# Graph attention by group sums: another order on TensorE and GpSimd, and other queues for loads and stores

**Profile.** One profiled execution on the slowest core, in us unless ns is written; L12 is line 12 of the kernel. 1 busy time (PEld: TensorE's weight loads), 2 busy tenths in 40 slices (PEclk: granted clock), 3 DMA queues, 4 the chain that ended last, 5 costly groups with the idle time before them and its releaser, 6 DMA issues. The chain is left out here.

```text
span 914.8 us, 14617 instructions
## 1 busy us (share of the span) xinstructions
PE 747.2 (82%) x4982; PEld 575.3 (63%) x4982; DVE 527.5 (58%) x1109; ACT 418.5 (46%) x689; POOL 170.5 (19%) x240
## 2 busy tenths in 40 slices
PE   4988556666666666757999999999999999999894
PEld 2653233444434433433698896898788989988783
DVE  7558584444444444443544226543788787888855
ACT  4225224333333334552744336421676666667640
POOL 7232573333333321030000000040000000000013
PEclk9999767776776777787999999999999999999998
DMA  8643755333333332646000010447667767767314
GB/s 267 143 92 56 113 140 148 104 104 90 92 102 114 99 96 91 202 153 242 0 1 1 1 70 0 139 155 278 228 223 236 228 230 236 239 226 247 123 40 146
DMA packets 104156, 125.63 MB, mean 137 GB/s; under 512 B 32401, under 2 KB 70059, under 8 KB 103563
## 3 DMA queue, kind: packets, MB, share of 16 engines
q1 hardware_dynamic: 96955, 115.06, 40.2%
q0 software_dynamic: 5600, 6.54, 3.3%
q10 hardware_dynamic: 1520, 3.01, 1.5%
HBM read 94.91 MB, written 29.67 MB: 136 GB/s over the span
## 5 line engine op out<-in xcount | busy, mean ns | idle before, releaser
L1047 PE MATMUL ps<-onehot,group_weights 128*32 128x314 bf16 x1272 | 85.3, 434 | 90.5 <-POOL group_weights L929 50.2
L1047 PEld LDWEIGHTS ps<-onehot,group_weights 128*32 128x32 bf16 x1272 | 47.1, 130 | 119.5 <-issue 60.2
L2153 PE MATMUL ps<-xT,w_hi 128*128 128x480 f32 (+7 forms) x512 | 110.5, 337 | 2.2 <-DVE hT L1972 2.2
L2153 PEld LDWEIGHTS ps<-xT,w_hi 128*128 128x128 f32 x512 | 82.1, 189 | 9.4 <-DVE hT L1972 4.0
L1009 ACT ACTIVATE exponents<-ps,small 126x628 f32<-126x628 f32 x40 | 31.4, 784 | 117.7 <-DVE small L961 117.7
L1958 DVE TENSOR_TENSOR w_lo<-weights_far,w_hi 128x1024 fp32r<-128x1024 f32 x64 | 78.0, 1219 | 2.5 <-ACT w_hi L2068 2.2
L948 DVE TENSOR_SCALAR onehot<-iota_h,windows 128x628 bf16<-128x628 f16 x212 | 75.9, 421 | 4.2 <-PE ps L1047 4.0
L961 DVE TENSOR_REDUCE small<-ps 126x1 f32<-126x628 f32 x40 | 32.3, 807 | 76.2 <-PE ps L1057 76.2
L929 POOL TENSOR_TENSOR group_weights<-windows,mask 128x288 bf16<-128x288 bf16 x53 | 49.3, 937 | 137.5 <-DVE mask L952 137.2
L2155 PE MATMUL ps<-xT,w_lo 128*128 128x240 f32 (+7 forms) x512 | 74.5, 268 | 0.0
L2155 PEld LDWEIGHTS ps<-xT,w_lo 128*128 128x128 f32 x512 | 73.5, 190 | 1.6
(11 more groups left out here) (309 smaller groups left out, 1582.4 us busy)
## 6 DMA issues: line engine op xcount, KB each, us to landing
weights_far<-in_L_ffn_w SPq DMA_DIRECT2D x64, 512.0 KB, 5.6
sums_scratch<-sums_out SPq DMA_DIRECT2D x53, 314.0 KB
weights_near<-in_L_ffn_w SPq DMA_DIRECT2D x32, 512.0 KB, 3.5
sums_in<-sums_scratch SPq DMA_DIRECT2D x40, 309.1 KB
weights_near<-in_L_gnn_W SPq DMA_DIRECT2D x4, 1024.0 KB, 6.3
weights_near<-in_L_ffn_sw SPq DMA_DIRECT2D x8, 512.0 KB, 5.3
weights_near<-in_L_gnn_Wqkv SPq DMA_DIRECT2D x3, 1024.0 KB, 7.9
weights_ff<-in_L_gnn_W SPq DMA_DIRECT2D x1, 3072.0 KB, 13.3
```

Source lines behind the costliest of these rows:

```text
L1047: last = pe.matmul(psW(w)[r, a, :], R[w % 3][:, j, :, part], onehot[w % 3][:, j, a * SH:(a + 1) * SH], start=part == 0, stop=part == 2)
L2153: pe.matmul(both(bank, cap), w[u % 2][0][:, c, cut], xT(r)[:, c, :, :], start=c == 0, stop=False)
```

**Timings so far.**

| | us |
|---|---|
| median of three runs | 917.2 (914.74 to 920.23) |
| the profiled execution | 916.49 |
| its span in the trace | 914.8 |
| TensorE's matmuls busy | 747.2 (82%) |
| VectorE / ScalarE / GpSimd busy | 527.5 / 418.5 / 170.5 |
| 240 to 260 us: TensorE / VectorE / ScalarE / GpSimd busy of 20 us | 13.84 / 7.06 / 6.94 / 7.49 |
| the same stretch: granted TensorE clock, as a share of full speed | 0.70 |
| 380 to 400 us (units without blocks): granted clock | 1.00 |
| sums of one block on TensorE (24 matmuls) | 1.76 or 1.00 |
| issue of one block's store, by SyncE | 0.33 to 0.35 where alone |
| issue of one block's four loads, by GpSimd / SyncE | about 2.3 / 1.9 |

**Task.**

```python
q, k, v = ...                                   # 625 nodes, 8 heads of 64
logits = einsum('ehd,ehd->eh', q[src], k[dst])
a = logits + dist_attn + path_attn              # one bias per edge and head
e = exp(a - segment_max(a, dst)[dst])
sa = e / segment_sum(e, dst)[dst]
agg = segment_sum(v[src] * sa[:, :, None], dst)
x = agg @ Wo + bo
...
```

**Patch.** TensorE: the logits and the weighted sums move from before the turn to behind it. Logits now come in the even units, for the next two units; weighted sums come at the end of the odd units, for the two units just turned. GpSimd: a block's load comes behind a multiplication instead of before it. From block 16 on SyncE loads all blocks (GpSimd loaded the odd ones before), with semaphores of their own, and ScalarE issues the stores of the block sums (SyncE did). One matmul instead of three keeps TensorE awake ahead of the stage.

```diff
+BOTH_QUEUES = 16
 # load_groups, groups_in, VectorE's wait: g_in[w % RING] -> g_in[w >= BOTH_QUEUES][w % RING]
 # SyncE
             def load(w):
-                if w < WB and w % 2 == 0:
+                if w < WB and (w % 2 == 0 or w >= BOTH_QUEUES):
...
             def blocks(ws):
                 for w in ws:
                     load(w + AHEAD)
-                    sp.wait_ge(w_copied, w + 1)
-                    sp.dma_start(sums_d[w, :, :], sums_out[w % 3]).then_inc(out_done[w % 3], 16)
 # GpSimd
             def load(w):
-                if w < WB and w % 2:
+                if w < BOTH_QUEUES and w % 2:
...
-            for w in range(LOADED, AHEAD):
-                load(w)
             for w in range(WB):
-                load(w + AHEAD)
                 pool.wait_ge(masked, w + 1)
...
+                load(w + AHEAD - 1)
 # ScalarE
+            def stored(w):
+                act.wait_ge(w_copied, w + 1)
+                act.dma_start(sums_d[w, :, :], sums_out[w % 3]).then_inc(out_done[w % 3], 16)
...
             exps(0)
+            stored(0)
+            stored(1)
             for w in range(2, leading):
                 copied(w)
+                stored(w)
...
                 for w in unit_blocks(u):
                     copied(w)
+                    stored(w)
 # TensorE
-            keep_awake(pe, psum[2], ident, iota_n, 3)
+            keep_awake(pe, psum[2], ident, iota_n, 1)
...
                 for w in ws[0:1]:
                     sums(w)
-                if u % 2 and u + 1 < UNITS_ALL:
-                    logits((u + 1) // 2)
-                if u % 2 == 0 and u:
-                    weighted_sums(u // 2 - 1)
                 turn(u)
+                if u % 2 == 0 and u + 2 < UNITS_ALL:
+                    logits(u // 2 + 1)
+                if u % 2:
+                    weighted_sums(u // 2)
                 for w in ws[1:]:
                     sums(w)
-            weighted_sums(UNITS_ALL // 2 - 1)
```

More of the change, by code:

```diff
@@ L167, in load_groups @@
         frm = region[bass.ds(starts[j], P * REC2)] if k else region[0:P * REC2]
-        eng.dma_start(windows[:, w % RING, j, :], frm.rearrange("(p c) -> p c", p=P)).then_inc(g_in[w % RING], 16)
+        eng.dma_start(windows[:, w % RING, j, :], frm.rearrange("(p c) -> p c", p=P)).then_inc(g_in[w >= BOTH_QUEUES][w % RING], 16)
 def groups_in(w):
-    return 16 * sum(min(GW, GROUPS - GW * i) for i in range(w % RING, w + 1, RING))
+    first = BOTH_QUEUES if w >= BOTH_QUEUES else 0
+    return 16 * sum(min(GW, GROUPS - GW * i) for i in range(first + w % RING, w + 1, RING))
 def keep_awake(pe, bank, ident, filler, times):
@@ L351, in projections @@
          "seg_ends", "windows_stored", "gaps_zeroed"))
-    g_in = [sem(f"windows_in{i}") for i in range(RING)]
+    g_in = [[sem(f"windows_{when}{i}") for i in range(RING)] for when in ("in", "later")]
     flat = banks.rearrange("p a n -> p (a n)")
@@ L943, in group_weights @@
             def group_weights(w):
-                dve.wait_ge(g_in[w % RING], groups_in(w))
+                dve.wait_ge(g_in[w >= BOTH_QUEUES][w % RING], groups_in(w))
                 wait_past(dve, w_ready, w - 2)
@@ L1182, in _ @@
                       "edge_poolown", "edge_own", "edge_counted", "edge_stored", "edge_tabled", "seg_rest", "seg_mid",
-                      "seg_grouped", "seg_ends", "windows_stored", "gaps_zeroed", *(f"windows_in{i}" for i in range(RING)),
+                      "seg_grouped", "seg_ends", "windows_stored", "gaps_zeroed", *(f"windows_{when}{i}" for i in range(RING) for when in ("in", "later")),
                       *(f"{name}{i}" for name in ("sums_out", "units_in") for i in range(3))))
```

**After the run.** The kernel now needs 6.8% less time.

The changed kernel takes 855.65 us (median of four runs, 848.49 to 856.76) against 915.97 for the kernel before (four runs): a ratio of 0.9319, 95% interval 0.9257 to 0.9381. The profiled execution's span fell from 914.8 to 854.6 us. That is faster, and within the range given, but 23 us slower than the 833 us predicted.

What follows compares the result with a forecast made beforehand. A four-engine loop was taken to bound the thirty units with blocks, TensorE's own work after the change. Savings of 80 us there and about 4 us in leading blocks, from 915.97 us, led to 833 us, range 798 to 875.

Steps and rivals of the forecast that it cites:

- A loop through four engines sets the pace, and the new order takes it apart: In the thirty units with blocks, a loop through four engines made ten units 78.5 us; reordering would leave TensorE's own work.
- SyncE has room for all loads: In the units with blocks, SyncE was said to be able to take all loads; no size was given.
- Ten units come to 52 us, a mixture of 59 at the lower clock and 45 at the full one, 80 us saved over thirty: Units with blocks: TensorE's work and waits, 52 us per ten instead of 78.5, saving 26 per ten, 80 for thirty.
- the sum for full speed: Ten units with blocks at full clock, block sums 1.00 us each: about 41 plus some 4 of GpSimd waits, 45 us.
- Leading blocks give 4 us: Leading blocks, paced by GpSimd at about 5 us for two: taking three loads from it gives about 4 us.
- the last ten units stay: The ten last units have no blocks; their chain of about 3.5 us a unit was to stay.
- ScalarE's stores are mostly hidden: In the units with blocks, stores cost perhaps 0.5 us each, mostly hidden: ScalarE needs about 39 of ten units' 52 us.
- The feared way to a slower kernel: In the units, ScalarE holds back each turn's norm; loop stays, 30 to 35 us added: 950 us; slower given 0.04.

**Why the prediction was right, and where a step failed.**

The kernel became faster because logits and weighted sums no longer stand on TensorE between one block's sums and the maximum that VectorE must take before it can prepare the next block. With this order alone in the kernel before, the time fell from 917.84 to 826.33 us, and without it, the rest of the change gave 908.12. It gained less than it could because the same change made SyncE load all later blocks and read their addresses: about 4.0 us of SyncE's instructions for each block and 0.89 us for each unit's rows paced the units at 64.1 us for ten. Without the address reads the changed kernel took 810.86 us (a probe that sums other edges), with half of the later loads on GpSimd again 813.9, against 855.65.

- *A loop through four engines sets the pace, and the new order takes it apart.* Right: ten units went from 78.5 us to 46.6 with TensorE's new order alone, and stayed at 78.5 with everything but the order.
- *SyncE has room for all loads.* This step failed, and no sum stood behind it. The issues alone (1.9 us for a block's four loads, 0.89 us for a unit's rows) would take 34 us of SyncE in ten units; the 2.06 us of table reads and register arithmetic ahead of each block, which the profile doesn't count as busy, make it 60, where 52 were forecast for everything. VectorE's wait for the rows rose from 3.5 to 61.7 us. The reads could be seen beforehand: between 205 and 284 us of the kernel before SyncE makes seven, 0.72 us in the median.
- *Ten units come to 52 us, a mixture of 59 at the lower clock and 45 at the full one, 80 us saved over thirty.* Mis-sized in both directions. With half of the later loads on GpSimd again, ten units took 44.9 us at a granted clock of 1.00, so that the sum for full speed was the fitting one and 98.5 us were to be had over thirty units (233.1 - 134.6). With SyncE as the pace ten took 64.1, and 54.0 us were had over thirty (233.1 - 179.1). The range of 798 to 875 us holds both 813.9 and 855.65, so that the hit says little about this step; that 833 us lies between the two is in part luck, as the step on SyncE made the forecast too fast and the mixture of clocks too slow. The clock fell too: after the turn's wait of 3.43 us the logits took 2.46 us, where they had taken 1.33 some eleven us earlier, and the granted clock was 0.84 from 220 to 240 us, a mixture of the levels of 1.2 and 2.4 GHz. The Trainium skill, in "TensorE: Matmul & The Clock Gate", section "What's actually happening", calls the throttled state the default that activity releases; the trace agrees, with 0.84 beside these waits and 1.00 with half of the later loads on GpSimd, where no turn waited more than 1.6 us for the norm. Whether the lower clock cost time of its own beside SyncE's full list was not isolated.
- *Leading blocks give 4 us; the last ten units stay.* The first turn came 4.3 us earlier, and 3.2 with everything but TensorE's order. GpSimd's first multiplication began 3.8 us earlier (97.87 against 101.65 us), as forecast, but the matmuls that keep TensorE awake were cut in the same change, and no run separates the two. The last ten units took 34.9 us instead of 32.4, and 32.1 to 32.9 in the four other kernels; why the changed kernel alone is slower there stays open.
- *ScalarE's stores are mostly hidden.* Right as far as tested: with the stores on ScalarE, 0.33 us each in the median, and SyncE relieved in either way, ten units took 44.2 and 44.9 us. The feared way to a slower kernel, ScalarE holding back the norm, shows in the trace as TensorE's wait for the norm, but ScalarE was itself waiting for VectorE, and VectorE for SyncE's rows.

Of the 60.2 us between the spans, 4.3 lie before the first turn, 54.0 between the 1st and the 31st, -2.4 up to the last, and 4.3 behind it. Those last 4.3 us come with the queues, not with the order: 4.9 us with everything but the order, none with the order alone, 1.0 with half of the later loads on GpSimd again. So most of them go with the loads that left GpSimd (503.5 against 506.8 us behind the last turn); by what way is not shown.

**What to carry to other kernels.**

Count a queue engine's whole instruction stream before it is given more work: here an address from a table cost it the table read and the arithmetic besides the issues, 2.06 us a block, and the page's busy times show none of it. When a change takes a long loop apart, ask which engine's stream is the next longest at the new pace; a placement that was free behind the old loop may set the new one. A wait is followed to its end: here TensorE named ScalarE, ScalarE named VectorE, VectorE a transfer, and the transfer had been issued late by SyncE, which waited 0.2 us in 64.

**What the runs showed of the hardware that was not expected.**

The read of a block's four addresses took 0.68 us in the median on SyncE (33 reads from 138 to 300 us of the changed kernel) and 0.33 us on GpSimd (26 in the kernel with half of the later loads on GpSimd). The engine alone doesn't make the difference. On SyncE the 25 reads right behind a unit's row load took 0.68 to 0.84 us; of the eight right behind another block's loads, seven took 0.30 to 0.31 and one 0.57. What makes a read longer there was not tested. The Trainium skill, in "DMA: Bandwidth & Descriptors", section "Latency and other measured facts", puts the floor of such a read at about 600 ns: the reads behind a row load agree, those of 0.30 us on SyncE and 0.33 us on GpSimd lie below it, and there the measurement decides.

The single issue of a load took 0.333 us on SyncE and 0.537 us on GpSimd in the median. A block's loads cost the two engines nearly the same: about 4.0 us on SyncE, and on GpSimd, in the timeline of the kernel with half of the later loads there, 2.2 to 2.3 us of issues behind 1.1 to 1.6 us without any. GpSimd carried these loads beside its multiplications, and ten units took hardly longer than with the address reads left out (44.9 against 44.2 us).
